# Order of ScalarE's row scalings and TensorE's turns in the tail of a decoder block

## What was changed

`add_own` signals every row instead of every batch, and `finish` waits for each row's signal. ScalarE scales rows 3 and 4 ahead of `copy_weights(2)` instead of behind it. TensorE turns row 5 at the start of the last unit, in front of its wait for the copied probabilities, and row 6 where it turned row 5; row 5's logits then come in front of the turn of row 7. ScalarE's copies of rows 5 and 6 both fall into the last unit.

```diff
-        SUMS_TURNED = {3: (0, 1), 4: (2,), 5: (3,), 6: (4,), 7: (5,)}
+        SUMS_TURNED = {3: (0, 1), 4: (2,), 5: (3,), 6: (4,), 7: (5, 6)}
...
             def add_own(k):
                 act.wait_ge(share_ready, k + 1)
                 for b in range(*BATCHES[k]):
-                    last = nc.scalar.activation(X[:, b, :], X[:, b, :], ACT.Identity, bias=offset[:, b:b + 1],
-                                                scale=factor[:, b:b + 1])
-                last.then_inc(own_done, 1)
+                    nc.scalar.activation(X[:, b, :], X[:, b, :], ACT.Identity, bias=offset[:, b:b + 1],
+                                         scale=factor[:, b:b + 1]).then_inc(own_done, 1)
...
             group(NG - 1, 1, True)
-            copy_row(6)
             copy_row(7)
             spread_of(*BATCHES[2], 3 * NB)
             load_table(ACT.Exp)
             add_own(0)
             copy_weights(1)
             router_exponentials(2)
+            add_own(1)
             copy_weights(2)
-            add_own(1)
             add_own(2)
...
             def finish(k, rows):
-                dve.wait_ge(own_done, k + 1)
                 for b in rows:
+                    dve.wait_ge(own_done, b + 1)
                     dve.wait_ge(mix_ps, b + 1)
...
+                    if last_group and b == 7:
+                        turn_sum(5)
                     pe.wait_ge(pT_ready, ONE + n + 1)
...
                     if last_group:
-                        for done in SUMS_TURNED.get(b, ()):
+                        for done in SUMS_TURNED.get(b, ()) if b < 7 else (6,):
                             turn_sum(done)
...
             cross_output(NG - 1, 1, NB - 1)
             turn_weights(0)
-            turn_sum(6)
+            logits(2, (5,))
             turn_sum(7)
-            logits(2, (5, 6, 7))
+            logits(2, (6, 7))
             turn_weights(1)
```

## The program it belongs to

```python
def _L0_ffn_ref(hidden_states, router_weight, router_bias, expert_bias):
    K_TOP = 8
    B, S, H = hidden_states.shape          # 8, 128, 512
    E = router_weight.shape[0]             # 64
    T = B * S
    flat = hidden_states.reshape(T, H)     # layernorm(x)
    logits = jnp.einsum('th,eh->te', flat, router_weight) + router_bias
    scores = jax.nn.softmax(logits, axis=-1)
    topk_w, topk_idx = jax.lax.top_k(scores, K_TOP)
    w_sum = topk_w.sum(axis=-1, keepdims=True)
    w_dense = jnp.zeros((T, E), dtype=scores.dtype).at[jnp.arange(T)[:, None], topk_idx].add(topk_w)
    bias_mix = jnp.einsum('te,eh->th', w_dense, expert_bias)
    out = flat * w_sum + bias_mix
    return out.reshape(B, S, H)
...
x = x + _L0_ffn_ref(_layernorm(x, axis=-1), ...)
```

## Baseline

| what | before |
| --- | --- |
| device time, median of 3 | 806.0 us (805.79 to 806.45) |
| profiled execution, its own time | 800.85 us |
| its span | 799.0 us |
| mean granted TensorE clock, share of full | 0.997 |
| TensorE busy | 758.9 us (95%) |
| VectorE busy | 538.5 us (67%) |
| ScalarE busy | 440.9 us (55%) |
| GpSimd busy | 385.3 us (48%) |
| last stores, issue to landing | 2.0 / 2.1 / 2.7 us (least, median, most) |

### One profiled run, no edit

How to read it: one execution, slowest core, us unless ns; L and a number is a source line. 1 busy time by engine, 2 the same in 40 slices (tenths; PEclk the granted TensorE clock), 3 DMA queues, 4 the chain that set the end, 5 groups by cost and what they waited for, 6 DMA issues and landing times.

```text
span 799.0 us, 14873 instructions
## 1 busy us (share of the span) xinstructions
PE 758.9 (95%) x4436; PEld 623.1 (78%) x4436; DVE 538.5 (67%) x1961; ACT 440.9 (55%) x1481; POOL 385.3 (48%) x448
## 2 busy tenths in 40 slices
PE   6779999999989888999999999999999999999997
PEld 6657777777867766888888888888888888888874
DVE  5767656655666557676676676676676676676765
ACT  3778767766777853444444444444444444444556
POOL 4564454444534537464464464464464464463411
PEclk9999999999999999999999999999999999999999
DMA  7784422423322142212112112112112112100002
GB/s 250 243 180 117 145 84 81 132 83 92 116 98 85 54 132 77 69 40 80 40 41 80 41 40 80 41 39 80 40 41 80 40 41 80 41 13 2 16 1 106
DMA packets 64702, 62.75 MB, mean 79 GB/s; under 512 B 4688, under 2 KB 50912, under 8 KB 64624
## 3 DMA queue, kind: packets, MB, share of 16 engines
q1 hardware_dynamic: 64144, 60.67, 24.9%
q0 software_dynamic: 480, 1.14, 0.4%
HBM read 46.06 MB, written 15.73 MB: 77 GB/s over the span
## 4 chain that ended last, share of the span: by engine, by line
PE 74%; ACT 8%; DVE 6%; DMA 5%; SPq 3%; issue 3%; POOL 0%; ACTq 0%; DVEq 0%; POOLq 0%
PE bank L1348 10%; PE bank L1350 9%; PE bank L1349 9%; PE bank L1689 7%; PE bank L1685 7%; PE bank L1686 7%; PE bank L1623 7%; PE bank L1356 5%; ACT exps L665 4%; DMA k_split<-kT_l 2%; PE bank L1466 2%; PE bank L1718 2%; PE bank L1715 2%; PE bank L1716 2%; SPq L344 1%
## 5 line engine op out<-in xcount | busy, mean ns | idle before, releaser
L503 POOL TENSOR_TENSOR probs<-exps,rsums 128x256 f32<-128x256 f32 x256 | 162.8, 649 | 152.8 <-DVE rsums L991 142.3
L665 ACT ACTIVATE exps<-neg_scores,neg_max 128x128 f32<-128x128 f32 x512 | 199.4, 393 | 27.9 <-DVE neg_max L983 27.0
L898 ACT CAST pT_h<-bank 128x512 fp32r<-128x512 f32 x64 | 37.4, 585 | 137.5 <-PE bank L1356 137.5
L1348 PE MATMUL bank<-xn2T_l,wq_h 128*128 128x512 f32 x256 | 106.0, 414 | 0.7 <-POOL wq_l L556 0.7
L902 ACT CAST oT_h<-bank 128x512 fp32r<-128x512 f32 x64 | 37.6, 587 | 115.2 <-PE bank L1718 115.2
L1685 PE MATMUL bank<-wo_l,oT_h 128*128 128x512 f32 x256 | 100.4, 392 | 0.0
L1350 PE MATMUL bank<-xn2T_h,wq_l 128*128 128x512 f32 x256 | 100.3, 392 | 0.0
L1349 PE MATMUL bank<-xn2T_h,wq_h 128*128 128x512 f32 x256 | 99.9, 390 | 0.0
L1686 PE MATMUL bank<-wo_h,oT_h 128*128 128x512 f32 x256 | 99.7, 389 | 0.0
L665 ACT ACTIVATION_READ_ACCUMULATOR exps<-neg_scores,neg_max 128x1 f32 x512 | 97.2, 190 | 0.0
L556 POOL TENSOR_TENSOR wq_l<-ring,wq_h 128x512 fp32r<-128x512 f32 x32 | 41.3, 1291 | 97.9 <-ACT wq_h L823 97.9
(11 more groups left out here) (179 smaller groups left out, 1665.9 us busy)
## 6 DMA issues: line engine op xcount, KB each, us to landing
ring<-in_L_xattn_Wq SPq DMA_DIRECT2D x32, 256.0 KB, 2.8
ring<-in_L_xattn_Wo SPq DMA_DIRECT2D x32, 256.0 KB, 2.6
q_stack<-q_split SPq DMA_DIRECT2D x48, 128.0 KB, 2.6
k_cross<-kxT SPq DMA_DIRECT2D x8, 512.0 KB, 3.2
v_cross<-vx SPq DMA_DIRECT2D x8, 512.0 KB, 2.9
k_g<-k_cross SPq DMA_DIRECT2D x8, 512.0 KB, 3.9
v_in<-v_cross SPq DMA_DIRECT2D x8, 512.0 KB, 5.4
X<-in_x SPq DMA_DIRECT2D x8, 256.0 KB, 6.9
```

Of the source, the lines that this page charges most:

```text
L503: nc.gpsimd.tensor_tensor(probs[:, i, h], exps[:, i, h], rsums[:, i, h].unsqueeze(2).to_broadcast([P, UH // 2, P]), ALU.mult)\
L665: last = nc.scalar.activation(exps[:, i, h, :], neg_scores[:, i, h, :], ACT.Exp, bias=neg_max[:, i, h:h + 1], scale=-1.0, accum_out=sums[: ...
L1348: nc.tensor.matmul(ps, a_h, b_l, start=(first and t == 0), stop=False)
```

## A guess before measuring

The prediction took the tail, the last eight rows passing ScalarE, TensorE and VectorE, as the bound. Row 7 ending at about 794.4 us against 796.46 gave 2.1 us less; it expected 804.0 us, in a range of 803.2 to 805.1.

## Timing with the edit

New time over old: 0.9968, so close to no change.

The kernel takes 802.1 us after the change (median of 20 runs, 798.23 to 806.67) against 805.15 us before (20 runs, 801.22 to 807.13). The ratio is 0.9968, with a 95% interval of 0.9953 to 0.9984: faster by 0.32%, which is 2.6 us of 805.15 (1.3 to 3.8).

A forecast was written before the change was run, and what follows sets the result against it.

The forecast's parts named there:

- VectorE's gaps of 1.62 and 0.70 us: VectorE in the tail: waits for ScalarE's scaling of rows 3 and 4, then rows 5 to 7; both claimed to close.
- the starting level: Whole kernel's time before the change: 806.0 us, from which the forecast took 2 us.
- The size of the gain: Tail's last row, row 7: claimed to end at about 794.4 us against 796.46 before, 2.1 us less.
- The two scalings: ScalarE before the last copy of weights: scaling rows 3 and 4 takes 1.45 us, inside 1.79 us of idle time.
- The last mix as the new bound: TensorE in the tail: last mix ends at 793.7 us, so row 7 ends no earlier than about 794.4 us.
- The turned rows: TensorE in the tail: logits start earlier, but matter less as the last exponentials wait for scaling of rows 0 to 2.
- slip by 0.1 to 0.2 us: ScalarE's stretch in the tail: may start 0.1 to 0.2 us later, as row 7 is turned behind row 5's logits.
- rows 5 to 7 be scaled right behind the copy of the weights: ScalarE after the last copy: rows ready near 791.5, 792.3 and 793.0 us instead of all at 794.36.

## Looking back

### Why the direction was right and the time was not

The main cause of the gain is ScalarE: rows 3 and 4 are scaled in idle time that it spent waiting for TensorE's turned weights, and VectorE is told of each row. With these two edits alone VectorE's gaps of 1.62 and 0.70 us closed, and from the first turn of the routing weights to the end the kernel took 15.86 us instead of 17.76: 1.90 us of the 2.16 us by which the whole change shortens the end of the kernel.

- The step that failed is the starting level: the forecast was 806.0 us minus 2 us, with a range of 1.9 us. The median of three runs was taken as the kernel's level. Over 20 runs the kernel before had a median of 805.15 and a spread from 801.22 to 807.13 us; the kernel after spread from 798.23 to 806.67. The profiled execution of the kernel before, at 800.85 us, had already lain 5 us under those three runs. A range that narrow could hold a difference, not a level. Of the 1.9 us between the forecast 804.0 and the measured 802.1, 0.85 us is this level; even from 805.15 the forecast gain of 2.1 us leads to 803.05, just under the range.
- The other 1.05 us is the difference of the two medians, 3.05 us, over the 2 us that were taken off. The ratio of the timed runs, 0.9968 (0.9953 to 0.9984), contains the forecast gain (2.1 us of 805.15 is a ratio of 0.9974); what lies beyond it isn't resolved.
- The size of the gain: the forecast put it at 2.1 us, from 796.46 to 794.4 us for the last row. From ScalarE's copy of the last unit's probabilities to the end of the span the traces show 24.44 us before and 22.28 after, 2.16 us less. The size held, in part by luck: the forecast gave all of it to ScalarE's scaling and its signals, which alone gave 1.90 us. It left the last mix where it was, and that came 0.24 us earlier (16.07 us behind the copy of the probabilities instead of 16.31); it let the last row end 0.7 us behind the mix, and that took 795.29 - 794.43 = 0.86 us.
- The two scalings fit into the idle time: forecast 1.45 us in 1.79, measured 1.51 us. The Trainium skill, page "ScalarE: Activation LUTs", section "What ACT_TABLE_LOAD costs", has an activation cost a fixed time plus 0.833 ns for each element, with some 93 ns for each operand that is a column of values and back-to-back ones overlapping by as much; an estimate from it for 512 elements with two such operands is 0.80 us. The trace agrees: 800 ns each before, and 1.51 us for two.
- The last mix as the new bound: forecast, and seen in the chain after, where VectorE's last row starts 0.11 us behind the end of the mix (794.43 and 794.54).
- The turned rows: the forecast gave them no part of the gain, as the last exponentials wait for ScalarE's scaling of rows 0 to 2. They do wait for it, but TensorE had one turn less to do in front of the last mix. With only the turns and the logits moved, the end of the kernel was 0.29 us shorter than before, and both gaps were still there. What of it counts is row 5's turn inside TensorE's wait: with ScalarE's order, the signal per row and that turn only, the last row ended 19.81 us behind the copy of the probabilities, and 19.77 with everything.
- The forecast let ScalarE slip by 0.1 to 0.2 us, as row 7 is turned later; the slip was there: the scaling of row 0 began 786.20 - 775.52 = 10.68 us behind the copy of the probabilities, 10.52 before. It also let rows 5 to 7 be scaled right behind the copy of the weights; they waited another 0.38 us for GpSimd's offset. That cost nothing, as row 7 was scaled by 791.91 + 2.22 = 794.13 us, ahead of the end of the mix at 794.43.

Where that spread of the timed runs lies is visible in the traces. ScalarE's copy of the last unit's probabilities started at 774.56 us before and 775.52 after; with only the turns and logits moved at 776.95, with only ScalarE's order and the signal per row at 775.25, with only the signal per row at 776.02, with only the order at 776.40, and with ScalarE's order, the signal per row and row 5's turn at 778.08, though no instruction ahead of that unit's start differs on any engine. The granted clock falls at different times in them: its mean from 60 to 70 us was 1.00 before and 0.93 after; from 300 to 320 us it was 1.00 in four of the seven, and 0.91 with only the turns and logits moved, with only the signal per row, and with ScalarE's order, the signal per row and row 5's turn. The timed runs point the same way: of 31 runs of the kernel before, one with a mean clock of 0.986 took 809.68 us and one with 0.998 took 801.13. An estimate from these two, 0.012 of some 800 us if the time follows the clock, is 9.6 us, about as much as the 8.55 us between them. That the clock makes up the whole of it isn't shown. Nor is it shown how much of the timed gain is the clock's: the median of the runs' mean clocks was 0.994 in the 20 runs after and 0.992 in those 31 before, and by the same estimate 0.002 are worth 1.6 us.

### What to carry to other kernels

Look for an engine that waits in front of an instruction while later instructions of its own already have their inputs: moving these into the wait cost next to nothing here (1.51 us of scaling in 1.79 us of idle time; with only ScalarE's order changed the copy of the weights behind them started 15.78 us behind the copy of the probabilities, and 15.79 before). Signal the consumer as finely as it consumes; ScalarE's order alone and the signal per row alone each gave 1.3 us, and together 1.9, because the next bound, TensorE's last mix, lay only that far away. Forecast a difference from the profile, and give the absolute time a range as wide as the runs themselves show.

### What the runs showed of the hardware

- TensorE's granted clock fell near the end of the kernel, while TensorE was at work, in one of seven executions (with only ScalarE's order and the signal per row changed): to 0.50 from about 778 to 781 us, some 2 us after a wait of 1.20 us for ScalarE's copy of the probabilities, and the stretch took 1.61 us longer (8.29 against 6.68). The Trainium skill, page "TensorE: Matmul & The Clock Gate", section "Part 1: The HAM clock gate (the "warmup" mystery)", names two levels, 2.4 and 1.2 GHz; the trace agrees, with 1.00 and 0.50. About the same wait in the kernel before (1.21 us), with only the signal per row (1.18 us) and with only the order (1.20 us) brought no fall. The change shortens it to 0.77 us by turning row 5 in it; whether that makes such falls rarer remains open.
- The stores come close to being the next bound: rows of 256 KB leave VectorE every 0.70 us, and the stores moved 379 to 385 GB/s from 794 to 796 us after the change (256 KB at 385 GB/s is 0.68 us). With ScalarE's order, the signal per row and, of the turns, only row 5's, rows left every 0.73 us, but one issue of a store took 1149 ns, the longest landing was 2.9 us instead of 2.2, and the kernel ended 0.5 us later behind its last sum. Why that issue took so long isn't shown.
